# The first cross attention's key and weight products in the last block of the self-attention before it, one program for the whole kernel, and the end of a token loop written out

## The chip, the core and the metric

One core of a Trainium2 chip. The metric is device time in microseconds of one execution; for the kernel before it is the median of three runs. TensorE multiplies matrices and writes PSUM, VectorE, ScalarE and GpSimd work element by element, and SyncE issues the transfers. GpSimd touches no PSUM here.

## What is computed

Two decoder layers on 2 sequences of 1024 tokens, width 256, with a context of 77 rows. The parts that matter are the first layer's self-attention (16 heads of 64, softmax over the queries), its cross-attention (16 heads, keys and values from the context and one null row) and its quantised feed-forward, each followed by a residual and a layer norm, and then the second layer:

```python
x = _layernorm(x + _L0_attn_ref(x, ...))
x = _layernorm(x + _L0_xattn_ref(x, ctx_768, mask, ...))
x = _layernorm(x + _L0_ffn_ref(x, w1, w2))
x = _layernorm(x + _L1_attn_ref(x, ...))
x = _layernorm(x + _L1_xattn_ref(x, ctx_768, ...))
x = _layernorm(x + _L1_ffn_ref(x, ...))

def _L0_xattn_ref(x, context, mask, g_norm, null_kv, Wq, Wkv, Wout, g_out):
    x = layer_norm(x, g_norm)
    q = x @ Wq
    k, v = jnp.split(context @ Wkv, 2, axis=-1)      # 16 heads of 64, a null row ahead of each
    sim = einsum('bhid,bhjd->bhij', q, k) * scale     # hidden context rows masked
    out = einsum('bhij,bhjd->bhid', softmax(sim), v) @ Wout
    return layer_norm(out, g_out)
```

## The kernel before, in words

Stages follow one another: `self_attention_0` in a program block of its own, then a second block with `token_stage_0` (the rest of layer 0 and the start of the second self-attention), the attention of layer 1 and `token_stage_1`. At the end of the first block the engines wait for each other (line 365), and SyncE waits for its last stores.

**The self-attention.** `self_attention_0` runs over 16 blocks m, a pair of heads of one sequence each, and in a block over four pairs of key tiles; a step i handles tiles 2i and 2i + 1. TensorE has, by hand: `score(2i)`, some of the twelve `project` units of block m + 1, `score(2i + 1)`, then `weigh` of the two tiles of the step before. A `score` waits until VectorE's `masked` (line 555) has taken both maxima of the tile before, since both use the same PSUM tile `ps_s`. ScalarE takes the exponentials (line 513), VectorE scales the values (`scale_v`, lines 561 and 567), and after a block ScalarE's `take_out` copies the result, which SyncE stores to `heads_d`. The last block, m = 15, has no `project` of a next one. PSUM is full: `ps_s` has four banks, `ps_o` and `ps_p` two each. When the last projections have left `ps_p`, GpSimd clears the value operand `vbd` (line 153).

**The folding.** The cross-attention has so few context rows that its weights are multiplied together first: per head pair the keys and values of the context (line 1120, items 0 to 15, keys and values in turn), per pair and half of the width the key side times Wq (line 1127, 16 items, into `keep.wk0`), and 20 products of the value side and Wout (line 1137, into `keep.vw0`). VectorE takes the keys (line 1431) and half of the key-side products (line 1435), ScalarE the rest (lines 1316, 1320, 1324). Four PSUM banks go round. The operand `kbd`, which VectorE clears (line 1412), holds the keys on a block diagonal. All of it is at the start of `token_stage_0`: 32 items and three of the 20 in turn 0, the others in turns 1 and 2.

**The token loop.** `token_stage_0` handles 16 tiles of 128 tokens in turns u = 0 to 19; a step with lag k handles tile u - k in turn u: output projection of the heads (`out_projection`, line 1147) at lag 0, cross `scores` (line 1172) at lag 1, `weigh` (line 1192) at lag 2, the quantised feed-forward's first product at lag 3 (`turn_x2`, `hidden`), its second, the tile's output and `values` at lag 4 (`turn_hidden`, `feed_forward`, `turn_x3`, `values`). The order of each engine within a turn is fixed by the engine's `turn` function. In turn 0 VectorE's `residual_1` of tile 0 waits for the output projection and for GpSimd's `add_bc` (line 1599). In the last turns the next attention's four projections (`nxt.project`, line 672) and its first two score products (`nxt.score`, line 689) are placed between the steps:

```python
if u == NT + 1:
    pe.wait_ge(pt_out, NT * NW)
    pe.wait_ge(xnt_out, NT)
    nxt.project(pe, 0)
    nxt.project(pe, 1)
if u == NT + 2:
    nxt.score(pe, 0)
if u == NT + 3:
    nxt.score(pe, 1)
```

`weigh` and `feed_forward` use one PSUM bank, `ps_c`, in turn. When the last `weigh` is done and GpSimd is through with its turns, it clears two operands of the second folding (lines 837, 838).

Of the kernel before, what the change touches and what calls it, by code (L numbers as in the profile page):

```python
# [8 lines left out]
ALU = mybir.AluOpType  # L9
# [7 lines left out]
P = 128  # L17
# [54 lines left out]

class Room:
# [13 lines left out]
class FoldInputs:  # L87


    def __init__(self, t, src, name, pairs, null, rooms=None):  # L90
# [5 lines left out]
        if null:  # L96
            self.nul = t.sb(name + "_nul", [P, 2])
            self.gain = t.sb(name + "_gain", [P, D])
            self.last = t.sb(name + "_last", [P, pairs, 1])
            self.folded = t.sem(name + "_folded")  # L100
        else:
            self.nul = None
# [27 lines left out]
class CrossStart:  # L130


    def __init__(self, nc, t, src, base):
        self.vbd = Room(nc, base, nc.sbuf_usable_end).sb("x0_vbd", [P, NP0, B, 2 * P + 2 * J0])
        self.mask = t.sb("x0_mask", [1, B, CTX], U8)
        self.hide0 = t.sb("x0_hide0", [1, B, J0])
        self.top = (nc.sbuf_usable_end - 16384) // 32 * 32
        self.heads = Room(nc, self.top, nc.sbuf_usable_end).sb("t0_heads", [P, 2, NP0, 2 * P])
        self.mask_in, self.hide_s = t.sem("x0_mask_in"), t.sem("x0_hide_s")
        self.v_clear = t.sem("x0_v_clear")  # L140
        self.heads_in = [t.sem("t0_heads_in_%d" % i) for i in range(2)]
        self.loads = [(self.mask[:], src["mask"], self.mask_in)]

    def load_heads(self, sp, keep, k):
        sp.dma_start(self.heads[:, 1 - k % 2], keep.heads_d[:, :, k * 2 * P:(k + 1) * 2 * P].rearrange("h p n -> p h n")).then_inc(self.heads_in[k % 2], 16)

    def hide_row(self, nc, pool):
        nc.gpsimd.memset(self.hide0[:, :, 0:1], 0.0)
        pool.wait_ge(self.mask_in, 16)
        nc.gpsimd.tensor_scalar(self.hide0[:, :, 1:J0], self.mask[:], -UNSEEN, UNSEEN, ALU.mult, ALU.add).then_inc(self.hide_s, 1)  # L150

    def clear(self, nc):
        nc.gpsimd.memset(self.vbd[:], 0.0).then_inc(self.v_clear, 1)  # L153
# [162 lines left out]
def self_attention_0(nc, keep, given, ffn, fold, ready, start, loads):  # L316
# [9 lines left out]
    with ExitStack() as stack:  # L326
        t = Tensors(nc, stack)
# [11 lines left out]
        ps_s = t.ps("a0_ps_s", [P, 2, S])  # L339
        ps_o = t.ps("a0_ps_o", [P, S])  # L340
        ps_p = t.ps("a0_ps_p", [P, S])
# [23 lines left out]
        with nc.Block() as block:  # L365

            @block.sync
            def _(sp):
                def store(m):
                    sp.wait_ge(done, m + 1)  # L370
                    sp.dma_start(keep.heads_d[m // B, :, m % B * S:(m % B + 1) * S], out_sb[:, m % 2]).then_inc(stored[m % 2], 16)

                def load(hp):
                    if hp >= 2:
                        sp.wait_ge(proj, (hp * B - 2) * PARTS)
                    dst, of, landed = given.pair_load(hp)
                    sp.dma_start(dst, of).then_inc(landed, 16)

                for dst, of, landed in loads:
                    sp.dma_start(dst, of).then_inc(landed, 16)  # L380
                for m in range(NB):
                    if m >= 1:
                        store(m - 1)
                    if m % B == 1 and m // B + 2 < NP0:
                        load(m // B + 2)
                    if m == 4:
                        ffn.exchange(sp)
                    if m == 10:
                        sp.wait_ge(ffn.done, 2)
                        for dst, of, landed in fold.late:  # L390
                            sp.dma_start(dst, of).then_inc(landed, 16)
# [3 lines left out]
                for i in range(2):  # L395
                    sp.wait_ge(stored[i], NB // 2 * 16)
# [1654 lines left out]
```

## Time and profile before

| what | us |
|---|---|
| median of three runs | 1037.0 (1036.07 to 1038.57) |
| the profiled execution, as a run | 1039.72 |
| its span in the profile | 1037.9 |
| first block (self-attention), about | 0 to 498 |
| first score product of the token loop | 522.5 |
| last output of the token loop transposed | 833.3 |

In the rows, a line is that of the kernel before; a timeline merges instructions of one kind, "x" is their count, and the bracket at the end tells how long the engine had been idle and what ended that. Matmuls are pipelined and a duration contains the pipeline's tail, so that work is best read from start to start; each fp32 matmul shows as two instructions. PEclk is the granted clock of TensorE, 1.00 for 2.4 GHz and 0.50 for 1.2 GHz.

### The profile page before, as it was taken

The numbers are of one execution on the slowest core, as the hardware profiler recorded it, in microseconds if no ns is written. First come the engines' busy times: TensorE is split into PE (matmuls) and PEld (weight loads), VectorE is DVE, ScalarE is ACT, GpSimd is POOL, SyncE is SP. The second block draws the span as 40 slices with busy tenths as digits, with TensorE's granted clock in tenths as the row PEclk, the third lists the DMA queues.
The fourth block names the chain that finished last, engine by engine and source line by source line (L and its number), as shares of the span: only waits on it lengthen the run. The fifth ranks groups of instructions, "written<-read, shape, count | busy, mean of one in ns | idle before, by whom it ended". The sixth has DMA issues, their size and how long they took to land.

```text
span 1037.9 us, 14162 instructions
## 1 busy us (share of the span) xinstructions
PE 984.7 (95%) x4804; PEld 608.5 (59%) x4820; DVE 612.8 (59%) x1760; ACT 534.4 (51%) x1348; POOL 209.7 (20%) x371
## 2 busy tenths in 40 slices
PE   7999999999999999997899999999998789989997
PEld 4444444444444444442677777777775466867885
DVE  2557454566455555454444888888886434456776
ACT  1555555555555555554354666675765222344552
POOL 0300000000000000010123343434432111125664
PEclk9999999999999999998999999999999989999999
DMA  9210100001013100001210112102001040101100
GB/s 331 95 37 21 36 21 18 24 21 36 21 36 82 36 21 21 1 21 62 85 51 15 38 51 72 51 1 72 1 12 51 0 147 21 46 31 37 41 31 31
DMA packets 25307, 47.40 MB, mean 46 GB/s; under 512 B 2301, under 2 KB 15764, under 8 KB 24340
## 3 DMA queue, kind: packets, MB, share of 16 engines
q1 hardware_dynamic: 25236, 46.50, 13.5%
q8 instruction: 39, 0.64, 0.3%
q14 instruction: 32, 0.26, 0.1%
HBM read 31.80 MB, written 14.68 MB: 45 GB/s over the span
## 4 chain that ended last, share of the span: by engine, by line
PE 46%; DVE 3%; ACT 1%; POOL 1%; issue 1%; POOLq 0%
PE t_ps_c L1192 7%; PE t_ps_w L1172 5%; PE t_ps_a L1147 5%; PE t_ps_o L1771 3%; PE t_ps_s L1753 3%; PE a_ps_s L689 3%; PE a_ps_o L710 3%; PE t_ps_w L1180 2%; PE t_ps_f L1788 2%; PE t_ps_x L1243 1%; PE t_ps_c L1227 1%; PE t_ps_h L1211 1%; PE a_ps_t L701 1%; PE t_ps_s L1761 1%; PE t_ps_h L1137 1%
## 5 line engine op out<-in xcount | busy, mean ns | idle before, releaser
L555 DVE CUSTOM_DVE_ANT_0 a_probs<-a_ps_s,a_hide 128x1024 f32<-128x1024 f32 (+7 forms) x256 | 183.8, 755 | 206.9 <-PE a_ps_s L437 206.9
L513 ACT ACTIVATE a_probs<-a_probs,a_negmax 128x1024 f32<-128x1024 f32 (+7 forms) x256 | 196.2, 768 | 212.6 <-DVE a_negmax L555 212.6
L437 PE MATMUL a_ps_s<-a_q_t,a_k_t 64*128 64x512 f32 (+3 forms) x768 | 160.5, 522 | 10.1 <-DVE a_negmax L555 10.1
L453 PE MATMUL a_ps_o<-a_probs,a_v_s 128*64 128x512 f32 (+3 forms) x768 | 140.3, 501 | 1.4 <-DVE a_v_s L567 1.2
L415 PE MATMUL a_ps_p<-a_xt,a_w 128*128 128x512 f32 x256 | 124.8, 621 | 7.4 <-DMA a_xt<-in_xt 6.4
L437 PEld LDWEIGHTS a_ps_s<-a_q_t,a_k_t 64*128 64x128 f32 x768 | 61.6, 187 | 83.1 <-issue 39.7
L453 PEld LDWEIGHTS a_ps_o<-a_probs,a_v_s 128*64 128x64 f32 x768 | 48.7, 137 | 85.3 <-issue 77.0
L415 PEld LDWEIGHTS a_ps_p<-a_xt,a_w 128*128 128x128 f32 x256 | 45.8, 193 | 82.6 <-issue 73.8
L153 POOL MEMSET x_vbd<- 128x6592 f32 x1 | 5.6, 5597 | 425.5 <-DVE a_v L546 425.5
L422 PEld LDWEIGHTS a_ps_p<-a_w,a_xt 128*128 128x128 f32 x512 | 60.8, 192 | 19.4 <-issue 19.4
L1172 PE MATMUL t_ps_w<-k_wk,t_nt 128*128 128x390 f32 (+1 forms) x192 | 70.6, 517 | 1.4 <-ACT t_nt L1328 1.3
L1192 PE MATMUL t_ps_c<-k_vw,t_pt 128*128 128x256 f32 (+1 forms) x320 | 71.8, 379 | 0.0
L1340 ACT ACTIVATE t_pr<-t_ps_w,t_mx 128x78 f32<-128x78 f32 x256 | 60.2, 334 | 17.5 <-DVE t_mx L1470 17.2
L1147 PE MATMUL t_ps_a<-k_wc,t_heads 128*128 128x256 f32 x256 | 61.5, 386 | 4.2 <-PEq L365 4.2
L422 PE MATMUL a_ps_p<-a_w,a_xt 128*128 128x128 f32 x512 | 64.1, 278 | 0.0
L1192 PEld LDWEIGHTS t_ps_c<-k_vw,t_pt 128*128 128x128 f32 (+1 forms) x320 | 59.6, 190 | 7.4
L1147 PEld LDWEIGHTS t_ps_a<-k_wc,t_heads 128*128 128x128 f32 x256 | 48.6, 194 | 14.8 <-issue 5.0
L1605 POOL TENSOR_TENSOR t_pr<-t_pr,t_rsm 128x624 f32<-128x624 f32 x32 | 39.3, 1229 | 84.8 <-DVE t_rsm L1479 83.0
L1172 PEld LDWEIGHTS t_ps_w<-k_wk,t_nt 128*128 128x128 f32 x192 | 35.2, 190 | 28.3 <-issue 13.0
L513 ACT ACTIVATION_READ_ACCUMULATOR a_probs<-a_probs,a_negmax 128x1 f32 x256 | 48.0, 187 | 0.0
L1825 ACT ACTIVATE t_pr<-t_ps_s,t_mx 128x77 f32<-128x77 f32 x128 | 31.1, 326 | 30.4 <-DVE t_mx L1858 29.4
L1594 POOL TENSOR_TENSOR t_rstd<-t_ve,k_neghalf 128x1 f32<-128x1 f32 x80 | 44.1, 552 | 6.3
(222 smaller groups left out, 1492.6 us busy)
## 6 DMA issues: line engine op xcount, KB each, us to landing
d_heads<-a_out SPq DMA_DIRECT2D x16, 512.0 KB, 2.8
t_heads<-d_heads SPq DMA_DIRECT2D x8, 1024.0 KB, 5.4
a_w<-in_a_w SPq DMA_DIRECT2D x8, 384.0 KB, 3.8
x_wkv<-in_w_t SPq DMA_DIRECT2D x2, 1024.0 KB, 11.9
t_xb<-in_x SPq DMA_DIRECT2D x8, 256.0 KB, 5.6
d_x<-t_x SPq DMA_DIRECT2D x4, 512.0 KB, 6.8
a_xb<-d_x SPq DMA_DIRECT2D x2, 1024.0 KB, 8.5
d_x<-a_x SPq DMA_DIRECT2D x16, 128.0 KB, 1.7
```

The lines of the kernel that those rows point to most:

```text
L415: mm = pe.matmul(ps_p[:, at], w[:, hp % 2, which, e, :], xt[:, e, b * S + half * HALF:b * S + (half + 1) * HALF], start=e == 0, stop=e == ...
L422: mm = pe.matmul(ps_p[:, tile * P:(tile + 1) * P], xt[:, e, tok:tok + P], w[:, hp % 2, V, e, :], start=e == 0, stop=e == DC - 1)
L437: mm = pe.matmul(ps_s[:, h, lo:hi], k_t[rows, m % 2, q0:q0 + P], q_t[rows, m % 2, lo:hi], start=True, stop=True)
L453: mm = pe.matmul(ps_o[rows, lo:hi], v_s[:, j % PB, rows], probs[:, j % PB, h, lo:hi], start=j == 0, stop=last)
L513: nc.scalar.activation(probs[:, j % PB, h, kt * P:S], probs[:, j % PB, h, kt * P:S], ACT.Exp, bias=negmax[:, m % 2, j, h:h + 1], scale=-1. ...
L555: nc.vector.tensor_tensor_reduce(probs[:, j % PB, h, q0:S], ps_s[:, h, q0:S], hide[:, 0:S - q0], -1.0, 3.4e38, ALU.add, ALU.min, negmax[:, ...
L1147: mm = pe.matmul(ps_a[:, 0:D], hb[:, 1 - t // L, p, t % L * P:(t % L + 1) * P], keep.wc[:, p, :], start=p == 0, stop=p == NP0 - 1)
L1172: mm = pe.matmul(ps, nt[:, t % 2, e, :], keep.wk0[:, b, e, cols], start=e == 0, stop=e == DC - 1)
L1192: mm = pe.matmul(ps_c[:, 0:D], pt[0:w, t % 2, i, :], keep.vw0[0:w, n // (NT // B), i, :], start=i == 0, stop=i == len(BLK) - 1)
L1340: ins = nc.scalar.activation(pr[:, t % 2, (h + k) * J0:(h + k + 1) * J0], ps[:, k * J0:(k + 1) * J0], ACT.Exp, bias=mx[:, t, h + k:h + k + 1])
L1594: nc.gpsimd.tensor_tensor(rstd[:, k, t, :], ve[:, k, t, :], keep.neghalf[:], ALU.pow).then_inc(rstd_s[k], 1)
L1605: nc.gpsimd.tensor_tensor(v, v, rsm[:, t, heads].rearrange("p (h o) -> p h o", o=1).broadcast_to([P, H0 // 2, J0]), ALU.mult).then_inc(prn, 1)
```

## The change

The whole kernel is one program block: no engine waits for all others between the self-attention and the token loop, and each later step waits for what it needs. A class `Folding0` takes the place of `CrossStart` and of the folding code in `token_stage_0`. Its items are three key groups (three head pairs at a time, six matmuls, two copies each), 13 key-side products, two value groups, a key-side product, the last value group, two key-side products, then the 20 value-side products as before. In block m = 15, items 4p to 4p + 3 are put behind the two score products of pair p, two behind each; the output projection of tile 0 and items 16 to 18 come ahead of the last two `weigh`, items 19 to 21 behind. They go through the two banks of `ps_p`; the value-side products have those of `ps_o` too. Two steps of the order of waits: GpSimd's first memsets of the token stage, ahead of its first `add_bc`, wait for the last `weigh` of the self-attention; VectorE takes items 18 and 20 behind `residual_1` of tile 0. `kbd` lies in the second half of `vw0`, and GpSimd clears it and writes the null keys and values. In the token loop the turns end with u = 16, and what is left is written out, step by step, for each engine; the last `weigh` has a bank of its own (`cross`). The diff, without changes of indentation:

```diff
+class Folding0:
+    BLK = blocks_of(W0)
+    GROUP = 3
+    ITEMS = ([("k", 0), ("k", 1), ("k", 2)] + [("w", i) for i in range(13)]
+             + [("v", 0), ("v", 1), ("w", 13), ("v", 2), ("w", 14), ("w", 15)]
+             + [("vw", i) for i in range(B * len(BLK))])
+    BY_DVE = [kind == "k" or kind == "w" and n % 2 == 0 for n, (kind, _) in enumerate(ITEMS)]
...
+    def bank(self, n):
+        return self.first[n % 2] if n < self.N_VW else self.second[(n - self.N_VW) % 4]
...
+    def out_projection(self, pe, n):
+        pe.wait_ge(self.scored[0], self.scored[1])
+        pe.wait_ge(self.keep_in, self.rest)
+        pe.wait_ge(self.heads_in[0], 16)
+        for half in range(2):
+            self.project_heads(pe, n, half)
...
+    def hide_keys(self, sp):
+        sp.wait_ge(self.hide_s, 1)
+        self.taken(sp, 9)
+        self.taken(sp, 10)
...
+            if 2 <= n < self.N_VW:
+                self.taken(pe, n - 2)
+            if self.N_VW <= n < self.N_VW + 2:
+                pe.wait_ge(self.done[0], self.done[1])
+            if n >= self.N_VW + 2:
+                self.taken(pe, n - 4)
...
 # self_attention_0, SyncE
+            start.load_heads(sp, 0)
+            sp.wait_ge(qk_out, NB * 4)
+            start.load_x(sp, 0)
+            start.hide_keys(sp)
                 store(NB - 1)
-                for i in range(2):
-                    sp.wait_ge(stored[i], NB // 2 * 16)
-                sp.wait_ge(ready.keep_in, ready.rest)
+            sp.wait_ge(stored[1], NB // 2 * 16)
 # TensorE
+                late = m == NB - 1
+                if i == NB * PAIRS:
+                    start.out_projection(pe, 0)
+                    start.tensor(pe, 16, 19)
                     if i < NB * PAIRS:
                         score(2 * i)
+                    if late:
+                        start.tensor(pe, 4 * p, 4 * p + 2)
...
                         score(2 * i + 1)
+                    if late:
+                        start.tensor(pe, 4 * p + 2, 4 * p + 4)
                     if i > 0:
                         weigh(2 * i - 2)
                         weigh(2 * i - 1)
+            start.tensor(pe, 19, start.N_VW)
 # GpSimd
+            start.clear_keys(pool)
                 pool.wait_ge(proj, NB * PARTS)
                 pool.wait_ge(qk_out, NB * 4)
                 pool.wait_ge(v_out, NB * 2)
-                start.clear(nc)
+            start.clear_values(pool)
 # ScalarE: the same places behind the exponentials, then
+            start.scalar(act, 16, 19)
                 take_out(NB - 1)
+            start.scalar(act, 19, start.N_VW)
 # VectorE: behind scale_v, and behind the second maxima
+                if m == NB - 1:
+                    start.vector(dve, 4 * p, 4 * p + 2)
                     masked(2 * i + 1, 0)
                     masked(2 * i + 1, 1)
+                if m == NB - 1:
+                    start.vector(dve, 4 * p + 2, 4 * p + 4)
...
 # token_stage_0, TensorE, turn 0
-                    fold_all(0, N_VW - NP0)
+                    start.tensor(pe, first, first + 4)
                     at(turn_queries, 0)
-                    fold_all(N_VW - NP0, N_VW + 3)
+                    start.tensor(pe, first + 4, first + 5)
...
             turns(turn)
+            last(weigh, 15)
+            last(turn_hidden, 13)
+            pe.wait_ge(pt_out, NT * NW)
+            pe.wait_ge(xnt_out, NT)
+            nxt.project(pe, 0)
+            last(turn_x2, 14)
+            last(feed_forward, 13)
+            last(hidden, 14)
+            last(turn_x3, 13)
+            nxt.project(pe, 1)
+            last(values, 13)
+            pe.wait_ge(normed[CN], NT)
+            nxt.project(pe, 2)
+            last(turn_hidden, 14)
+            nxt.project(pe, 3)
+            last(turn_x2, 15)
+            last(hidden, 15)
+            last(feed_forward, 14)
+            nxt.score(pe, 0)
+            last(turn_x3, 14)
+            last(values, 14)
+            last(turn_hidden, 15)
+            last(feed_forward, 15)
+            nxt.score(pe, 1)
+            last(turn_x3, 15)
+            last(values, 15)
...
 # VectorE, turn 0
                     at(residual_1, 0)
-                    take(0, 4)
+                    start.vector(dve, 16, start.N_VW)
                     at(x1_of, 0)
-                    take(4, 8)
                     at(queries_of, 0)
-                    take(8, N_VW)
...
             turns(turn)
+            last(x2_of, 14)
+            last(quantise_x2, 14)
+            last(cross_stats, 15)
+            last(cross_norm, 15)
+            last(residual_2, 15)
+            last(x2_stats, 15)
+            last(residual_3, 13)
+            last(x2_of, 15)
+            last(hidden_max, 14)
+            last(x3_of, 13)
+            last(round_hidden, 14)
+            last(quantise_hidden, 14)
+            last(quantise_x2, 15)
+            last(residual_3, 14)
+            last(hidden_max, 15)
+            last(x3_of, 14)
+            last(round_hidden, 15)
+            last(quantise_hidden, 15)
+            nxt.masked(dve, 0)
+            last(residual_3, 15)
+            last(x3_of, 15)
             nxt.masked(dve, 1)
 # GpSimd
+            pool.wait_ge(start.weighed[0], start.weighed[1])
+            pool.wait_ge(start.v_clear, 3)
             nc.gpsimd.memset(nrm[:, :, D - 1:D], 1.0).then_inc(ones, 1)
             nc.gpsimd.memset(x3[:, :, 3:4], 1.0).then_inc(ones, 1)
             nc.gpsimd.memset(nxt.hide[:, 0:S - P], 0.0).then_inc(nxt.zeros, 1)
...
```

## Rows read from the trace of the kernel before

**Rows 1.** Busy time by stretch: length; PE, PEld, DVE, ACT, POOL; clock, DMA
```profile
460.00:498.00 38.00, 24.74 (x116) 8.64 (x112) 15.99 (x46) 16.46 (x38) 5.60 (x1) 0.91 0.17 56
522.00:780.00 258.00, 254.52 (x1287) 195.56 (x1299) 195.74 (x580) 162.49 (x425) 99.43 (x184) 1.00 0.12 39
780.00:838.00 58.00, 42.54 (x187) 27.04 (x189) 33.46 (x91) 21.73 (x46) 12.16 (x20) 0.89 0.10 31
```

**Rows 2.** Waits of TensorE, 455 to 545: us in total, times, longest
```profile
PE a_ps_s L437 <- DVE a_negmax L555: 8.3, 4, 2.5
...
PE t_ps_a L1147 <- PEq L365: 4.2, 1, 4.2
...
PE a_ps_o L453 <- DVE a_v_s L567: 1.0, 1, 1.0
```

**Rows 3.** Timeline of TensorE, first seam: start, us, operation, [idle before, releaser]
```profile
465.74 0.49 PE L437 MATMUL a_ps_s<-a_q_t,a_k_t 64*128 64x128 f32 x4 [2.46 <-DVE a_negmax L555]
466.36 3.45 PE L453 MATMUL a_ps_o<-a_probs,a_v_s 128*64 128x128 f32 x12
...
481.81 0.92 PE L437 MATMUL a_ps_s<-a_q_t,a_k_t 64*128 64x384 f32 x4 [1.93 <-DVE a_negmax L555]
482.66 2.15 PE L453 MATMUL a_ps_o<-a_probs,a_v_s 128*64 128x384 f32 x12
...
498.31 5.12 PE L1147 MATMUL t_ps_a<-k_wc,t_heads 128*128 128x256 f32 x16 [4.18 <-PEq L365]
503.26 0.69 PE L1120 MATMUL t_ps_c<-x_ctx_t,x_wkv 96*128 96x156 f32 x4
...
511.75 0.69 PE L1127 MATMUL t_ps_c<-x_kbd,x_wq_t 128*128 128x312 f32 x2
...
522.53 4.35 PE L1172 MATMUL t_ps_w<-k_wk,t_nt 128*128 128x468 f32 x12
526.72 3.62 PE L1147 MATMUL t_ps_a<-k_wc,t_heads 128*128 128x256 f32 x16
```

**Rows 4.** Timeline of VectorE, first seam
```profile
463.31 1.22 DVE L555 CUSTOM_DVE_ANT_0 a_probs<-a_ps_s,a_hide 128x1024 f32<-128x1024 f32 x1 [1.49 <-PE a_ps_s L437]
...
504.49 0.61 DVE L1431 COPY x_kbd<-t_ps_c 64x154 f32<-64x154 f32 x2
...
512.47 0.48 DVE L1435 TENSOR_SCALAR k_wk<-t_ps_c 128x312 f32<-128x312 f32 x1 [0.41 <-PE t_ps_c L1127]
```

**Rows 5.** Timeline of GpSimd, first seam
```profile
461.96 5.60 POOL L153 MEMSET x_vbd<- 128x6592 f32 x1 [425.48 <-DVE a_v L546]
...
502.06 0.73 POOL L1599 TENSOR_TENSOR t_xb<-t_xb,k_rows 128x256 f32<-128x256 f32 x1 [2.89 <-DMA t_xb<-in_x]
```

**Rows 6.** Busy time by stretch, one microsecond behind the first long wait
```profile
468.00:469.00 1.00, 1.00 (x6) 0.12 (x2) 0.00 (x0) 0.00 (x0) 0.00 (x0) 0.50 0.00 0
```

**Rows 7.** Timeline of TensorE, second seam
```profile
792.86 3.60 PE L672 MATMUL a_ps_s<-k_x3t,k_wqk 128*128 128x512 f32 x8
...
802.22 4.49 PE L1192 MATMUL t_ps_c<-k_vw,t_pt 128*128 128x256 f32 x20
...
813.09 0.28 PE L1202 MATMUL t_ps_x<-k_ident_b,t_xq 128*128 128x128 bf16 x2
...
820.77 3.81 PE L689 MATMUL a_ps_s<-k_x3t,a_q_t 128*128 128x512 f32 x8
...
833.32 0.69 PE L1237 MATMUL t_ps_x<-k_ident,t_x 128*128 128x128 f32 x2 [6.14 <-DVE t_x L1447]
```

**Rows 8.** Timeline of VectorE, second seam
```profile
806.75 0.43 DVE L1440 BATCH_NORM_STATS2 t_st<-t_ps_c 128x6 f32<-128x256 f32 x1 [1.63 <-PE t_ps_c L1192]
...
810.43 0.41 DVE L1447 TENSOR_SCALAR t_x<-t_r,t_mv,t_rstd 128x256 f32<-128x256 f32 x1 [0.93 <-POOL t_rstd L1594]
...
829.32 3.95 DVE L1447 TENSOR_SCALAR t_x<-t_r,t_mv,t_rstd 128x256 f32<-128x256 f32 x1 [0.93 <-POOL t_rstd L1594]
```

**Rows 9.** Timeline of GpSimd, second seam
```profile
830.29 2.83 POOL L838 MEMSET x_vbd<- 128x3280 f32 x1
```

More of the change, by code:

```diff
@@ L152, in clear @@
-    def clear(self, nc):
-        nc.gpsimd.memset(self.vbd[:], 0.0).then_inc(self.v_clear, 1)
+        self.x_in = [t.sem("t0_x_in_%d" % i) for i in range(2)]
+        self.outp = t.sem("t0_outp")
+        self.loads = [(self.mask[:], given.mask, self.mask_in)]
+        self.early_lo = nc.sbuf_base
+        self.early = Room(nc, self.early_lo, self.top)
+        self.xb_place = self.early.at
+        self.xb = self.early.sb("t0_xb", [P, G, D])
+        self.x = given.x
+        with ExitStack() as stack:
+            p = Tensors(nc, stack)
+            p.ps("t0_ps_below", [P, 3, 512])
+            self.ps_a = p.ps("t0_ps_a_0", [P, 512])
@@ new lines, in use, with count, taken @@
+    def use(self, ps_o, ps_p, done, projected):
+        self.first = (ps_p[:, 0:512], ps_p[:, 512:S])
+        self.second = (ps_o[:, 0:512], ps_o[:, 512:S]) + self.first
+        self.done, self.projected = done, projected
+    def bank(self, n):
+        return self.first[n % 2] if n < self.N_VW else self.second[(n - self.N_VW) % 4]
+    def count(self, n):
+        return sum(d == self.BY_DVE[n] for d in self.BY_DVE[:n + 1])
+    def taken(self, engine, n):
+        engine.wait_ge(self.by_v if self.BY_DVE[n] else self.by_a, self.count(n))
@@ L924, in scalar, with token_stage_0 @@
                 self.nc.scalar.copy(self.keep.vw1[0:rows, b, i, :], bank[0:rows, 0:D]).then_inc(self.by_a, 1)
-def token_stage_0(nc, t_, src, keep, given, start, late_lo, early_lo, later, block):
+def token_stage_0(nc, t_, src, keep, ready, start, late_lo, later, block):
     ident, ident_b = keep.ident, keep.ident_b
@@ L1596, in add_bc @@
             def add_bc(n, t):
+                if n == 0:
+                    pool.wait_ge(ready.keep_in, ready.rest)
                 if t % L == 0:
@@ L1619, in _, with last @@
             nc.gpsimd.memset(nxt.hide[:, 0:S - P], 0.0).then_inc(nxt.zeros, 1)
+            def last(step, n, *more):
+                step(n, n % G, *more)
             turns(turn)
+            last(rstd_of, 15, CN)
+            last(rstd_of, 15, X2N)
+            for n in (13, 14, 15):
+                last(rstd_of, n, X3N)
             pool.wait_ge(o_s, NT)
@@ L1985, in program @@
+            keep.x3t = t.sb("k_x3t", [P, DC, TOK])
+            keep.vw1v = t.sb("k_vw1v", [P, NT, D])
+            late_lo = nc.sbuf_base
+            attn, folding, rest = token_stage_0(nc, t, src, keep, ready, start, late_lo, cross_1, block)
             token_stage_1(nc, t, src, keep, out, rest, attn, folding, block)
```

879 lines of the change are left out of this document (450 added, 429 removed).

## The prediction, made before the changed kernel ran

> **What bounds the kernel now.** I read the busy time of each engine by stretch first [rows 1]. Between 522 and 780 us TensorE has no idle time to speak of; idle time lies at two seams. From 460 to 498 it is busy 24.74 of 38 us, from 780 to 838 it is busy 42.54 of 58; no other engine is full there (VectorE 15.99 and 33.46). So both seams are chains in which TensorE waits for somebody; after them TensorE sets the time again, and what a seam gives up reaches the end. Then the waits around the first seam [rows 2]: four waits of a score product for the masked maxima of the one before it, 8.3 us in all, one of 1.0 us for the scaled values, and 4.2 us at the border between the two blocks, where TensorE waits for the last head pair's copy, its store and the other engines. Last the TensorE timeline [rows 3]: the last block (m = 15) has no projection of a next one to put between its two score products of a pair, so the maxima are waited for in the open. After 2.46 us of idle time the granted clock is 0.50, the level of 1.2 GHz [rows 6], and twelve weighing products take 3.45 us instead of 2.15; after the border sixteen output products take 5.12 us against 3.62 later [rows 3]. The wait of 1.93 us in the same block left no such mark: the twelve products right behind it are the 2.15 us ones.
>
> **The change, first seam.** From the end of the last block's first score product (465.74 - 2.46 = 463.28) to the first score product of the token stage (522.53) TensorE spends 59.25 us [rows 3]. Idle: 8.3 + 1.0 + 4.2 = 13.5 [rows 2]. Lower clock: three falls of about 1.5 us each (3.45 - 2.15 = 1.3, and some of the score product behind it; a second one like it after the next wait, 2.2 us; 5.12 - 3.62 = 1.5) [rows 3] = 4.5. The rest, 41.3 us, is work at 2.4 GHz. The change does the same work: 16 key and value products of 0.53 us and 16 weight products (503.26 to 511.75 for the first 16, as much again behind them [rows 3]) go from behind the border to m = 15 and its end. Two more value-weight products precede the first score product, and are missing behind it, where TensorE was the bound too: no difference.
>
> What waiting is left I walk through. Pair 0: two key groups of three pairs (12 instructions, 1.6 us each) fill the 2.46 us gap and overrun it by 0.8. VectorE must scale the values first (to 466.3) and then copy two groups of 64x462 twice each. This shape isn't in the trace. The near rows are 64x154 (0.61 for two) and a masked maximum over 128x1024 (1.22 for one) [rows 4]; on the line between them a half takes 0.6, a group 1.2, which I take (bounds 0.6 and 2.5 for a group). The third key group needs the first one's bank, free at 467.5, and the first weight product the second's, at 468.7: 0.9 us of waiting. The masked maxima of the second tile come 2.5 us later than before, but no product asks for them sooner than 471.5, behind the weighing products. Pairs 1 to 3: two weight products (1.05) stand in gaps of 2.2, 1.9 and 1.7, so 1.15 + 0.85 + 0.6 are left, and 0.5 + 0.3 + 0.1 for the product behind, whose bank is evicted only after the scaled values. Together 0.9 + 2.6 + 0.9 = 4.4. After that tile 0's output products, the value groups and one weight product stand ahead of the last two weighings; these cover the 1.0 us wait, and the store of the last heads, which nobody needs before tile 8. The heads of the first two tiles are of batch 0 and were stored one block sooner.
>
> One new wait. Weight product 13 is evicted by VectorE, behind the residual of tile 0 in its queue; the residual waits for GpSimd's bias sum, and GpSimd now waits for the very last weighing, at about 504.3, then clears three constants (0.9, estimated by the rate of the 5.60 us memset for 904 elements, and a start), adds (0.73) [rows 5]; then VectorE has the residual and its statistics (1.1) and the eviction (0.48 [rows 4]), with four hand-overs of 0.06: 3.45 us. Weight product 14 needs that bank. One value group (1.06) lies beside it: 2.4 us idle. By the fall after 2.46 us, and none after 1.9, I count one fall of the clock behind it, 1.5. ScalarE's and GpSimd's own evictions and copies (the null keys and values are now GpSimd's) end before anybody asks. The clearing of the key operand, 2496 elements against 6592 in 5.60 us [rows 5], so 2.1, moves from VectorE behind the border to GpSimd early in the kernel, where GpSimd stands idle: nothing. SyncE now waits for two weight evictions, about 485, ahead of the last store, which isn't ready before 505: nothing.
> Sum: -13.5 - 4.5 + 4.4 + 2.4 + 1.5 = **-9.7**. Ends: -6.7 if six of the eight waits in m = 15 are half a microsecond longer; -13.6 if the new wait and its fall of the clock don't show.
>
> GpSimd clears the value operand from 461.96 for 5.60 us [rows 5], and the key copies now run beside its end; in the drain a VectorE scaling that takes 0.41 lasts 3.95 beside GpSimd's memsets [rows 8, 9]. The Trainium skill (SBUF — State Buffer, SBUF: two separate sides) has VectorE and GpSimd hold a shared port pair in turn, for a whole instruction, when VectorE is in a two-port mode. By this rule alone the first key copy would start at 467.6, not 466.3, and the sum would be 1.3 worse. The same skill (VectorE: DVE Perf Modes, Why PSUM operands drop a tier) says that a copy out of PSUM can't be in that mode.
> Beside the 5.60 us memset the masked maximum at 463.31, which reads PSUM, took 1.22 us for 1024 elements [rows 4], and nothing of a lock shows in it; by this row the key copies aren't held, and the 1.3 stays out of the sum.
>
> **The change, drain.** Turn by turn, the kernel before puts two projections and the feed-forward steps of tiles 13 and 14 ahead of the last weighing (792.86 to 802.22) [rows 7]. Written out, the last weighing starts at 792.86 and ends 4.3 later, 9.4 us sooner. Its normalised result takes 3.7 us from the first statistics (806.75) to the scaling (810.43) [rows 8]: 802 now, as VectorE has residual 13 first. Then VectorE does the maximum of hidden 14 (1.2) and tile 13's output (0.4) before rounding: 804.4. TensorE waits for that tile's transpose from 801.0 to 804.4, with three projections behind it that could have run: 3.4 us idle, a fall of the clock by the rows above, +1.5. Then transpose 0.2, values 0.9, hidden transpose 0.45 and three projections of 1.72 (3.60 for two with the pipeline's tail [rows 7]): the transpose of tile 15 comes at 811.2 instead of 813.09. From there to the last output's transpose it was 20.2 us (833.32) [rows 7], with the second score product of the next attention (820.77, 3.65) ahead of the last hidden transpose; it now stands behind the last feed-forward, so 16.6. The 3.95 us scaling [rows 8] stays: GpSimd's memsets still stand right behind the last reciprocal root. Gain 1.9 + 3.65 = 5.5, less 1.5: **-4.0**. Ends: 0, if the VectorE order costs tile 15 more than I see; -6.5, without the fall and with the clock up again for the last values.
>
> Sum -9.7 - 4.0 = -13.7. The profiled execution has a span of 1037.9, and 1039.72 as a run, 1.8 outside the span and 2.7 above the median of the three runs, 1037.0; the difference is taken off the median: **1023.3**.
>
> **Rivals.** (1) Only the first seam pays: in the drain TensorE stands before tile 13's transpose with projections queued behind it, and VectorE serves tiles 14 and 15 alternately; if that stretches the way of tile 15 by 4 us the drain gives 0: 1037.0 - 9.7 = 1027.3. For it: 3.4 us of idle time by my own walk. Against: 9.4 us of head start. (2) The falls of the clock don't come, and the new wait is half hidden: two falls 3.0, half the wait 1.2, the last values at full clock 1.0, so 1037.0 - 13.7 - 5.2 = 1018.1. For it: 1.93 us without a fall [rows 3]. Against: both idle times come out at 2.4 us or more. (3) The change does little of what it says: evictions in VectorE's and ScalarE's queues, which now also hold the maxima and exponentials, delay these so much that the products fill gaps and open others; only the border's 4.2 us and the fall behind it are saved, and half of the drain: 1037.0 - 4.2 - 1.5 - 2 = 1029.3. Against: around m = 15 VectorE is busy 15.99 of 38 us [rows 1]. (4) Slower: the eight short waits in m = 15 hold the clock at 1.2 GHz through 42 us of products, at up to 42 us. It decides once some 16 us of work at full speed are done at half: 1040 and more. Against: 1.93 us in the same block left the clock up [rows 3], and mine are shorter.
>
> **How the numbers follow.** My forecast with its own terms (1020 to 1026) 0.52, (1) 0.18, (2) 0.15, (3) 0.11, (4) and others like it 0.04. For eight in ten the range goes from the lower part of (2) to the upper part of (1), with the eviction bound: 1017.5 to 1029. A measurement can tell 0.2%, 2.1 us: faster has all but (4) and a sliver of (3), 0.94; same 0.02; slower 0.04.
>
> **What would show it.** Right: no idle time of 4 us at the border; weighing products of m = 15 all near 2.15 us; the first score product of the token stage near 51 us after the end of m = 15's first one, with one wait of 2 to 2.5 us on a weight eviction shortly before; in the drain the last weighing straight behind turn 16, an idle time of about 3.4 us before tile 13's transpose, and the last output's transpose 4 us sooner relative to it; steady turns unchanged in length. Wrong: a granted clock of 0.50 inside m = 15; score products that wait for maxima longer than 1.2 us; a weight product waiting long for VectorE in m = 15; or a steady turn that changes its length.

## The result, and the profile after

| | median, us | runs | ratio to the kernel before, 95% interval |
|---|---|---|---|
| before | 1037.78 | 4 (1036.07 to 1039.38) | |
| changed | **1024.82** | 4 (1023.1 to 1026.37) | 0.9866 [0.9842, 0.9889] |
| changed, a second time (`after_again`) | 1024.76 | 5 (1023.88 to 1028.07) | 0.9882 [0.9862, 0.9902] |

The quotients of the medians, 0.9875 and 0.9885, lie inside the two intervals. The forecast was 1023.3 in a range of 1017.5 to 1029. The profiled execution of the changed kernel has a span of 1023.4, against 1037.9: 14.5 us less. By the working it would have been 1037.9 - 13.7 = 1024.2. To see where they went, I cut each trace at points that both kernels have: A, the end of the first score product of block m = 15; B, the start of the second score product of the token stage; C, the place where turn 16 ends (the first projection before, the last weighing after); D, the transpose of the last output (the last of [rows 7]).

| trace | start to A | A to B | B to C | C to D | D to end |
|---|---|---|---|---|---|
| before | 463.3 | 74.4 | 255.2 | 40.5 | 204.6 |
| before, a second trace (`before_again`) | 460.4 | 71.5 | 255.1 | 40.6 | 204.8 |
| changed | 461.3 | 65.3 | 255.3 | 36.8 | 204.6 |

The steady turns and the rest are the same to 0.2 us. The first seam gave 9.1 us and the drain 3.6. The 2.0 us ahead of A aren't the change's, as the second trace of before shows; and in that second trace the seam is 2.9 shorter too, by two falls of the clock that did not come. More on both below.

Busy time of each engine by stretch, of the changed kernel (columns as in [rows 1]):

```profile
460.00:498.00 38.00, 35.04 (x177) 19.30 (x176) 19.89 (x54) 16.21 (x40) 6.01 (x3) 1.00 0.15 50
498.00:514.00 16.00, 13.84 (x66) 9.97 (x65) 3.19 (x9) 6.57 (x14) 3.94 (x9) 0.89 0.35 119
...
768.00:826.00 58.00, 46.29 (x200) 28.99 (x199) 33.78 (x93) 23.94 (x49) 12.76 (x21) 0.91 0.16 54
```

Around m = 15 TensorE is now busy 35.04 of 38 us, at a clock of 1.00; before it was 24.74 at 0.91 [rows 1]. The waits of TensorE from 455 to 545, to be held against [rows 2]:

```profile
PE a_ps_p L277 <- DVE k_wk L311: 2.5, 2, 2.2
PE a_ps_s L627 <- DVE a_negmax L762: 2.0, 3, 0.9
PE t_ps_w L1321 <- ACT t_nt L1466: 0.9, 1, 0.9
PE a_ps_p L272 <- DVE x_kbd L307: 0.5, 1, 0.5
```

The border's 4.2 us and the 1.0 for the scaled values are gone, 8.3 us for maxima have become 2.0, and the forecast wait on a weight eviction is there, 2.16 us. In the timeline of TensorE:

```profile
465.56 1.33 PE L272 MATMUL a_ps_p<-x_ctx_t,x_wkv 96*128 96x156 f32 x8 [0.48 <-DVE x_kbd L307]
...
467.60 2.15 PE L643 MATMUL a_ps_o<-a_probs,a_v_s 128*64 128x128 f32 x12
...
489.95 1.32 PE L277 MATMUL a_ps_p<-x_kbd,x_wq_t 128*128 128x312 f32 x4
491.19 2.16 PE L643 MATMUL a_ps_o<-a_probs,a_v_s 128*64 128x256 f32 x12
...
493.28 3.72 PE L209 MATMUL t_ps_a<-k_wc,t_heads 128*128 128x256 f32 x16
...
506.21 1.54 PE L277 MATMUL a_ps_p<-x_kbd,x_wq_t 128*128 128x312 f32 x4 [2.16 <-DVE k_wk L311]
...
513.16 4.35 PE L1321 MATMUL t_ps_w<-k_wk,t_nt 128*128 128x468 f32 x12
```

The weighing products behind the first key groups take 2.15 us, not 3.45, and tile 0's output products 3.72, not 5.12 [rows 3]. Who made the 2.16 us is told by VectorE and GpSimd:

```profile
464.23 2.60 DVE L307 COPY x_kbd<-a_ps_p 64x462 f32<-64x462 f32 x4
...
504.69 0.42 DVE L1574 TENSOR_TENSOR t_r<-t_ps_a,t_xb 128x256 f32<-128x256 f32 x1 [11.64 <-POOL t_xb L1744]
...
505.71 0.45 DVE L311 TENSOR_SCALAR k_wk<-a_ps_p 128x312 f32<-128x312 f32 x1
```

```profile
460.03 5.59 POOL L239 MEMSET x_vbd<- 128x6592 f32 x1 [130.34 <-DVE a_v L753]
...
502.94 0.84 POOL L1766 MEMSET a_hide<- 128x896 f32 x1
503.86 0.72 POOL L1744 TENSOR_TENSOR t_xb<-t_xb,k_rows 128x256 f32<-128x256 f32 x1
```

GpSimd is free after the last weighing, clears, adds; then VectorE does the residual it had waited for through 11.64 us, and only behind that the eviction. The drain, on TensorE:

```profile
781.94 4.48 PE L1341 MATMUL t_ps_w<-k_vw,t_pt 128*128 128x256 f32 x20
...
793.27 0.44 PE L1390 MATMUL t_ps_x<-k_ident,t_x 128*128 128x128 f32 x2 [2.78 <-DVE t_x L1569]
793.55 3.27 PE L883 MATMUL a_ps_s<-k_x3t,k_wqk 128*128 128x512 f32 x4
...
801.76 0.27 PE L1351 MATMUL t_ps_x<-k_ident_b,t_xq 128*128 128x128 bf16 x2
802.88 1.04 PE L1360 MATMUL t_ps_h<-k_w1q,t_xqt 128*128 128x512 bf16 x4 [0.84 <-ACT t_xqt L1470]
...
818.78 0.69 PE L1390 MATMUL t_ps_x<-k_ident,t_x 128*128 128x128 f32 x2 [3.13 <-DVE t_x L1569]
819.93 2.07 PE L1396 MATMUL t_ps_x<-k_wvo,k_x3t 128*128 128x256 f32 x4 [0.46 <-ACT k_x3t L1489]
822.51 1.94 PE L912 MATMUL a_ps_t<-k_ident,a_pr 128*128 128x128 f32 x8 [0.51 <-issue]
```

The last weighing stands straight behind turn 16, TensorE idles before tile 13's transpose and runs most of the projection behind it at half the clock (0.50 from 794 to 797; 3.27 us for four instructions that take 1.88 or 1.94 elsewhere), and the last output is still waited for, 3.13 us instead of 6.14 [rows 7].

### The profile page after: what moved, and what is told of

Same layout as the page of the kernel before. It is cut to its first block, busy times and chain, and to the rows that moved or that the text cites. A ratio compares the mean times of both kernels' runs of the same rounds, so it can differ in the third digit from the quotient of the medians.

```text
span 1023.4 us, 14153 instructions
## 1 busy us (share of the span) xinstructions
PE 984.0 (96%) x4820; PEld 606.7 (59%) x4820; DVE 606.7 (59%) x1747; ACT 532.3 (52%) x1336; POOL 213.2 (21%) x376
## 3 DMA queue, kind: packets, MB, share of 16 engines
q1 hardware_dynamic: 25236, 46.50, 13.5%
## 4 chain that ended last, share of the span: by engine, by line
PE 88%; issue 5%; DVE 4%; POOL 2%; ACT 1%; DMA 1%; POOLq 0%; SPq 0%; DVEq 0%
PE a_ps_s L627 14%; PE a_ps_o L643 12%; PE a_ps_p L605 11%; PE t_ps_c L1341 6%; PE a_ps_p L612 6%; PE t_ps_w L1321 6%; PE t_ps_a L209 4%; PE t_ps_o L1925 3%; PE t_ps_s L1907 3%; PE a_ps_o L921 3%; PE a_ps_s L900 3%; PE t_ps_w L1329 2%; PE t_ps_f L1942 2%; PE t_ps_x L1396 2%; PE t_ps_c L1378 1%
## 5 line engine op out<-in xcount | busy, mean ns | idle before, releaser
L643 PE MATMUL a_ps_o<-a_probs,a_v_s 128*64 128x512 f32 (+3 forms) x768 | 138.0, 494 | 0.2 <-DVE a_v_s L774 0.2
L1341 PE MATMUL t_ps_c<-k_vw,t_pt 128*128 128x256 f32 x300 | 67.3, 379 | 0.0
L1341 PEld LDWEIGHTS t_ps_c<-k_vw,t_pt 128*128 128x128 f32 x300 | 55.9, 190 | 7.0
```

Source lines behind the costliest of these rows:

```text
L643: mm = pe.matmul(ps_o[rows, lo:hi], v_s[:, j % PB, rows], probs[:, j % PB, h, lo:hi], start=j == 0, stop=last)
L1341: mm = pe.matmul(cross(n), pt[0:w, t % 2, i, :], keep.vw0[0:w, n // (NT // B), i, :], start=i == 0, stop=i == len(BLK) - 1)
```

## Experiments

Theory: both seams pay, each by what its own walk says, and what is left of them are two queue orders (GpSimd's and VectorE's at the first seam, TensorE's in the drain) and the scaling that lies beside GpSimd's clearings. The rivals are the prediction's. The numbers of a stretch come from the trace of that run, from A, B, C or D as above. The runs were made in three series, with the kernel before in each (medians 1036.72, 1035.33 and 1036.84 us); a single edit moves the ratio by little more than its interval, so the stretch in the trace, of one execution, tells where the time went, and the ratio is the check on it. The changed kernel itself was timed for the result and in the first of these series only. Against its ratios, 0.9866 and 0.9882, the gain is 1.2 to 2.9 us for `e3` and `e6`, 2.6 to 4.2 for `e4` and 3.3 to 5.0 for `e9`, where the stretches below give 4.0, 3.4, 4.8 and 4.8.

**The drain put back** (`e1_old_drain`; beside it the changed kernel once more).

```diff
             turns(turn)
-            last(weigh, 15)
-            last(turn_hidden, 13)
...
+                if u == NT + 1:
+                    pe.wait_ge(pt_out, NT * NW)
+                    pe.wait_ge(xnt_out, NT)
+                    nxt.project(pe, 0)
+                    nxt.project(pe, 1)
...
```

> The changed kernel, unaltered, as the reference on this chip for the runs beside it. Both theories: about 13 us faster than the kernel before (ratio 0.9866 so far); from the end of the last block's first score product to the token stage's first score product 51.9 us, from the last weighing of the token stage to the last output's transpose 36.8 us.

> The changed kernel with the drain put back turn by turn, as it was before. My theory: the drain has given 3.6 us (36.84 against 40.46 us from the place of turn 16's weighing to the last output's transpose), so this is 3.6 us slower than the changed kernel, about 1028.4, and the first seam keeps its 51.9 us. Rival 1 (only the first seam pays): same time as the changed kernel, 1024.8. Rival 3 (the seam gives little): most of the 13 us goes, 1034.

Measured: 1028.11, ratio 0.9907 [0.989, 0.9924], 3.35 us above the changed kernel's 1024.76 on the same chip. A to B 65.3, C to D 40.5. Both seams pay, the drain 3.4 to 3.7 of it; rival 1 falls, and rival 3 with it.

**The border put back, the block left full** (`e5_border`).

```diff
-                if i == NB * PAIRS:
-                    start.out_projection(pe, 0)
-                    start.tensor(pe, 16, 19)
...
-            start.tensor(pe, 19, start.N_VW)
+            pe.wait_ge(stored[1], NB // 2 * 16)
+            start.out_projection(pe, 0)
+            start.tensor(pe, 16, start.N_VW)
...
```

> The changed kernel, with the key and weight products still in the last block, but TensorE waiting at the border for the store of the last heads, and tile 0's output products, the value products and the last three weight products behind it. My theory: the filled block keeps most of the gain. Back come 1.0 us (scaled values), 4.2 us (border) and 1.5 (a fall of the clock); away go the 2.16 us wait of weight product 14 and its fall of the clock (1.5), as the bias sum is done by then: 3.0 us slower than the changed kernel, 1027.8, bounds +1 and +6.7. Rival (the border was the whole gain, the filled block gives nothing): +9, 1034.

Measured: 1027.36, ratio 0.9904 [0.9886, 0.9921], 2.6 us above the changed kernel; A to B 67.75 instead of 65.3, 2.4 more. One row of TensorE:

```profile
498.82 5.20 PE L209 MATMUL t_ps_a<-k_wc,t_heads 128*128 128x256 f32 x16 [3.74 <-DMA d_heads<-a_out]
```

The store is waited for and the clock falls behind it (5.20 against 3.72), but the 2.16 us wait has gone; two waits on ScalarE's value copies (0.7 and 0.4 us) have come. The 1.0 us wait for the scaled values doesn't come back: the filled block covers it. So 2.4 of the seam's 9.1 us are the order of the work around the border (its wait and fall come back, the new wait and its fall go), and the rest is the full block.

**The new wait, from VectorE's side** (`e2_w13_first`) **and from GpSimd's** (`e6_bias_first`).

```diff
+                    start.vector(dve, 16, 19)
                     at(residual_1, 0)
-                    start.vector(dve, 16, start.N_VW)
+                    start.vector(dve, 19, start.N_VW)
```

> The changed kernel with VectorE's eviction of weight product 13 put ahead of the residual of tile 0 in its queue. My theory: the wait of 2.16 us of weight product 14 and the fall of the clock behind it (1.5) are on the path; product 15 then waits some 0.8 us for ScalarE's copy of the last value group, and the queries' transpose some 0.4 for tile 0's normalised queries (end 509.6 in the trace of after): 2.5 us faster than the changed kernel, 1022.3, and the first score product of the token stage at 49.4 us instead of 51.9. Rival (the normalised queries of tile 0 set the score product anyway): no change, 1024.8.

```diff
-                at(add_bc, 0)
+                if u > 0:
+                    at(add_bc, 0)
...
+            pool.wait_ge(start.v_clear, 3)
+            add_bc(0, 0)
             pool.wait_ge(start.weighed[0], start.weighed[1])
-            pool.wait_ge(start.v_clear, 3)
```

> The changed kernel with GpSimd's bias sum of tile 0 ahead of its wait for the last weighing. My theory: the eviction of weight product 13 was late only because the residual ahead of it waited for this sum, and the sum for the last weighing; now the residual is done near 498, so weight product 14 finds its bank free. As with the eviction put first: 3.0 to 3.2 us less up to the first score product of the token stage, 1021.2. Rival (the residual can't start sooner, its output products or GpSimd's roots hold it): no change, 1024.8.

Measured: 1021.25, ratio 0.9849 [0.9828, 0.987], and 1020.06, 0.9854 [0.9834, 0.9873]. A to B 62.25 and 61.9, that is 3.1 and 3.4 less; the timed gain of the first is 3.5. Two rows of TensorE with the eviction first:

```profile
505.18 0.79 PE L277 MATMUL a_ps_p<-x_kbd,x_wq_t 128*128 128x312 f32 x2 [0.40 <-ACT x_vbd L328]
...
510.28 4.35 PE L1321 MATMUL t_ps_w<-k_wk,t_nt 128*128 128x468 f32 x12
```

A wait of 2.16 us has become one of 0.40, and no clock falls. The wait and its fall were worth 3.5 us (3.1 and the 0.40 that is left), and were on the path. Either queue order undoes them; with GpSimd's, tile 0's normalised queries are also done 1.7 us earlier than with VectorE's, and that is worth the other 0.3.

**Projections first in the drain** (`e3_projects_first`).

```diff
-            last(turn_x3, 13)
             nxt.project(pe, 1)
-            last(values, 13)
             pe.wait_ge(normed[CN], NT)
             nxt.project(pe, 2)
+            last(turn_x3, 13)
+            last(values, 13)
```

> The changed kernel with the second and third projection put ahead of tile 13's transpose in TensorE's drain. In the trace of after TensorE stands 2.78 us before that transpose and runs the projection behind it at 1.2 GHz, while tile 15's quantised values lie ready from 796.35 and are transposed only at 801.76. My theory: the wait and the fall of the clock (1.3 us) go, all later steps move by 4.1 us: 1020.7, bounds -2.5 and -5. Rival (VectorE and ScalarE set the drain: the wait shows up again further down): within 1 us of the changed kernel, 1024.8.

Measured: 1020.49, ratio 0.9854 [0.9836, 0.9872]. C to D 32.9 instead of 36.8. The idle time at tile 13 and its fall of the clock are gone, tile 15's quantised values are transposed 15.85 us behind C instead of 19.82, and the 4.0 us stay saved to D. The ratio alone, 0.9854 against 0.9866 and 0.9882, would not have told so much. VectorE and ScalarE didn't set this part; TensorE's order did.

**The clearings later** (`e4_clear_later`) **and the scaling in another form** (`e9_other_form`).

```diff
-            pool.wait_ge(o_s, NT)
+            pool.wait_ge(normed[X3N], NT)
             folding.clear_operands()
```

> The changed kernel with GpSimd's two clearings of the next folding's operands put behind the scaling of tile 15 (they wait for it, not for the last weighing). My theory: the scaling takes 3.95 us instead of 0.41 only because these clearings run beside it; without them TensorE's wait of 3.13 us before the last output's transpose goes and the clock doesn't fall behind it (2 us at 818 to 824): 4.5 us faster than the changed kernel, 1020.3, bounds -3 and -5.5. Rival (the scaling is long for another reason, or the score product and ScalarE are late anyway): 1024.8.

```diff
-                norm_apply(X3N, n, t, r3[:, t % 2, :], x3[:, t, 4:D + 4])
+                if n < NT - 1:
+                    norm_apply(X3N, n, t, r3[:, t % 2, :], x3[:, t, 4:D + 4])
+                else:
+                    dve.wait_ge(rstd_s[X3N], n + 1)
+                    nc.vector.scalar_tensor_tensor(x3[:, t, 4:D + 4], r3[:, t % 2, :], mv[:, X3N, t, 0:1],
+                                                   rstd[:, X3N, t, :].broadcast_to([P, D]), ALU.subtract, ALU.mult).then_inc(normed[X3N], 1)
```

(`norm_apply` is a tensor-scalar; tile 15 alone gets the other form)

> The changed kernel; only the scaling of tile 15 in the drain is issued as another VectorE instruction (a scalar-tensor-tensor with the reciprocal root broadcast along the row, instead of a tensor-scalar); GpSimd's two clearings stay where they are, beside it. Theory A: VectorE is held only in the forms that work from SBUF alone at the fast rate (tensor-scalar, cast); this form then takes about 0.48 us beside the clearings, as the residual of the same size does alone, and the gain of the run with the later clearings comes here too: 4.5 to 5.7 us faster than the changed kernel. Theory B: anything that VectorE reads and writes in SBUF is slow beside GpSimd's clearings; the scaling stays near 3.95 us and the time at that of the changed kernel, ratio 0.987.

Measured: 1019.34, ratio 0.9841 [0.9825, 0.9857], and 1020.21, 0.9834 [0.9811, 0.9856]. The scaling of tile 15 on VectorE and what GpSimd did, in the changed kernel:

```profile
814.77 3.95 DVE L1569 TENSOR_SCALAR t_x<-t_r,t_mv,t_rstd 128x256 f32<-128x256 f32 x1 [0.94 <-POOL t_rstd L1737]
```

```profile
814.68 1.12 POOL L1048 MEMSET x_kbd<- 128x1232 f32 x1
815.75 2.83 POOL L1049 MEMSET x_vbd<- 128x3280 f32 x1
```

with the clearings later:

```profile
813.79 0.41 DVE L1569 TENSOR_SCALAR t_x<-t_r,t_mv,t_rstd 128x256 f32<-128x256 f32 x1 [0.93 <-POOL t_rstd L1737]
```

and in the other form, with the clearings where they were:

```profile
814.68 0.49 DVE L1675 SCALAR_TENSOR_TENSOR t_x<-t_r,t_mv,t_rstd 128x256 f32<-128x256 f32 x1 [0.93 <-POOL t_rstd L1742]
```

```profile
814.59 1.12 POOL L1048 MEMSET x_kbd<- 128x1232 f32 x1
```

Theory A: the same bytes, written beside the same clearing, take 0.49 us instead of 3.95, so it isn't traffic but the form of the instruction that is held. From C to D it is 33.4 and 33.5 instead of 36.8, and behind D another 1.3 to 1.5 us, as the clock no longer falls there. That second part varies: from D to the end the seven traces that wait 3.13 us at D take 203.7 to 205.1 us, the three that don't 203.1 to 203.4. The Trainium skill (SBUF — State Buffer, Who interferes with whom) says which VectorE instructions take the pair of ports shared with GpSimd: copies, casts and scalings from SBUF can, and one with two SBUF inputs meets only a GpSimd instruction that reads SBUF. The runs agree: 3.95 us and 0.49 beside clearings that only write.

**The cast of the identity** (`e8_cast_later`, `before_again`).

```diff
     def take_queries(self, nc, dve, bank, keep):
...
-        nc.vector.tensor_copy(keep.ident_b[:], keep.ident[:])
...
+                if i == 5:
+                    nc.vector.tensor_copy(keep.ident_b[:], keep.ident[:])
```

> The changed kernel with VectorE's cast of the identity moved from about 29 us, where it lies beside GpSimd's multiplication of 4.5 us, to the sixth pair of key tiles (near 65 us), where GpSimd is idle. In seven traces it ended each time within 0.1 us of the end of that multiplication, and took 2.04 to 3.34 us. Theory A (held until GpSimd's instruction ends): it takes 0.3 us or less there, TensorE's wait for the second tile's maxima (0.60 to 1.82 us in the seven traces) goes, 0.6 to 1.2 us faster than the changed kernel. Theory B (the cast is slow by itself): it takes 2 us or more wherever it stands, and the time doesn't change.

> The kernel before, unaltered, for a second trace of its first stage. In its first trace VectorE's cast of the identity took 3.34 us at 28.87, beside a GpSimd multiplication of 4.52 us, and TensorE waited 1.82 us and then ran at 1.2 GHz; in five traces of changed kernels the same cast took 2.16 to 2.68, the wait was 0.65 to 1.16 and the clock stayed up, and the first stage was 2 us shorter. Theory: that is chance in the landing of a load and not the change, so the second trace may show it smaller, with the last block starting near 459.3 us instead of 461.3. Rival: it belongs to the kernel before, and shows again with 1.8 us and a fall of the clock.

In the first trace of the kernel before, VectorE, GpSimd and then TensorE near 30 us:

```profile
28.87 3.34 DVE L240 CAST k_ident_b<-k_ident 128x128 bf16<-128x128 f32 x1
```

```profile
27.60 4.52 POOL L123 TENSOR_TENSOR x_wq_t<-x_wq_t,x_gain 128x2048 f32<-128x2048 f32 x1 [16.70 <-DMA x_wq_t<-in_wq_t]
```

```profile
32.68 2.52 PE L437 MATMUL a_ps_s<-a_q_t,a_k_t 64*128 64x384 f32 x8 [1.82 <-DVE a_negmax L555]
```

With the cast moved (VectorE), and in the second trace of before (TensorE):

```profile
66.56 0.22 DVE L780 CAST k_ident_b<-k_ident 128x128 bf16<-128x128 f32 x1
```

```profile
31.48 1.77 PE L437 MATMUL a_ps_s<-a_q_t,a_k_t 64*128 64x384 f32 x8 [0.60 <-DVE a_negmax L555]
...
462.88 0.49 PE L437 MATMUL a_ps_s<-a_q_t,a_k_t 64*128 64x128 f32 x4 [2.46 <-DVE a_negmax L555]
463.50 2.16 PE L453 MATMUL a_ps_o<-a_probs,a_v_s 128*64 128x128 f32 x12
```

The cast takes 0.22 us alone; beside the multiplication it ends when that ends, 2.0 to 3.3 us later, depending on when the load lands that GpSimd waits for. So theory A holds for the cast. Its gain doesn't: TensorE waits 0.60 us for the maxima in this run too, as it does in the second trace of before with a cast of 2.04; and 1023.33, ratio 0.9866 [0.9843, 0.9889], can't be told from the changed kernel. A later load makes it cost something: up to 0.6 us more of waiting in the other traces of the changed kernels (0.65 to 1.18), 1.2 us and a fall of the clock in the first trace of before. Nor does this run's trace give a price, since it has a fall of the clock in turn 16 (B to C 256.8) and none behind the 2.78 us before tile 13's transpose (C to D 35.1). `before_again` took 1034.37. The 2.0 us ahead of A are chance, not the change.

The same trace brought what I had not looked for: behind the 2.46 us wait in m = 15 the weighing products took 2.16 us, not the 3.45 of the first trace [rows 3]. The waits are the same in both traces (8.3, 4.2 and 1.0 us), the clock is not.

**All together** (`e7_all`): the edits of `e6`, `e3`, `e4` and `e8`, and the feed-forward of tile 14 ahead of the hidden product of tile 15.

```diff
-            last(hidden, 15)
             last(feed_forward, 14)
+            last(hidden, 15)
             nxt.score(pe, 0)
```

> Four edits together on the changed kernel: the bias sum of tile 0 ahead of GpSimd's wait (3.4 us from the trace), the second and third projection ahead of tile 13's transpose (4.0), the clearings behind the last scaling (5.7), the cast of the identity later (0.9); and, new, the feed-forward of tile 14 ahead of the hidden product of tile 15, which fills that product's wait of 0.84 us (0.8). Theory: all five lie at different places on the path and add up: 14.8 us less than the changed kernel, about 1009, ratio 0.974 to the kernel before. Rival (the three edits of the drain share one wait): at most 10 us less, 1014.

Measured: **1012.08**, ratio 0.9765 [0.9742, 0.9787], the fastest of all, 12.7 us below the changed kernel's median in the result and 10.5 to 12.1 by the ratios; expected were 14.8 and a ratio of 0.974, just outside the interval. The profiled execution took 1014.5, and its span is 10.8 us shorter than the changed kernel's: A to B 61.9 (3.4 less) and C to D 28.7 (8.1 less: 4.0, 3.4 and the 0.8 of the swap, so that the edits of the drain do add up); behind D 1.2 less. A lies 0.6 us later, so the moved cast shows no gain there, and 1.5 us are lost in turn 16, where B to C is 256.8 instead of 255.3; on TensorE:

```profile
772.31 2.04 PE L1330 MATMUL t_ps_w<-k_ident,t_pr 128*128 128x128 f32 x10 [1.08 <-POOL t_pr L1751]
...
774.56 5.27 PE L1342 MATMUL t_ps_c<-k_vw,t_pt 128*128 128x256 f32 x20
```

In the changed kernel the same two steps, behind a wait of the same 1.08 us, take 1.31 and 4.48. This execution has a fall of the clock there that the other had not. Of all thirteen traces only this one and that of `e8_cast_later` have it (1.95 and 5.36 there), the two with the cast moved; whether the moved cast brings it or it is chance, no run here shows.

## Why the prediction held, point by point

**The idle time of the first seam**, 13.5 us: right, and the same in both traces of before.

**What is left of it in m = 15**, forecast 4.4: measured 2.9. For the maxima 0.95 + 0.68 + 0.42 = 2.05 us against 2.6, since two weight products take 1.25 us there rather than 1.05 and so cover more of a gap; at the key groups 0.48 against 0.9; behind the evictions 0.34 against 0.9. The copies of the key groups, which the trace before didn't show, were taken at 0.6 us each and are 0.65 (2.60 for four).

**The new wait**, forecast 2.4: 2.16, with the queue that was named (GpSimd's clearing and sum, the residual, then the eviction), and the fall of the clock behind it, forecast at 1.5. `e2_w13_first` prices both at 3.5, where the working had 3.9. The first token score product came 51.9 us behind A, forecast near 51.

**The work that moved**, put at nothing ("The change does the same work"): it takes longer where it now stands. A pair of weight products takes 1.25 us from start to start in m = 15 (489.95 to 491.19), against 1.05 behind the border in the kernel before (511.75 to 512.80). TensorE loads the weights of a product in an operation of its own (PEld). In m = 15 the first load of the pair starts with its product (489.94); behind the border it started 0.14 us ahead (511.61). A load takes 0.19 us, so the extra 0.20 fits a load that is no longer hidden; no run isolates this cause. Without idle time and without the falls of the clock TensorE's work from A to B is 57.8 us (`e6_bias_first`, which has no new wait) against 55.6 in the second trace of before: 2.2 us more. The idle time left, forecast at 4.4 + 2.4 = 6.8, is 5.0. These two misses nearly cancel, so that the seam's sum comes out as near as it does is partly luck.

**The clock in the seam**, forecast -4.5: for the first trace the size is right (4.6 by its rows), but as a kind the term was wrong: three falls that one execution had were booked as the kernel's. In the second trace of before only the border's is there (5.38 us for the sixteen output products). So the seam gave 9.1 us against the one trace and 6.2 against the other. The forecast of -9.7 is near the first. The working itself says that the profiled execution was 2.7 us slower than the median, and still takes this execution's falls off the median. The medians, 13.0 and 12.0 us apart in the two comparisons, lie between the differences of the spans, 14.5 by the first trace of before and 9.1 by the second, so neither trace stands for the typical execution.

**The shared port.** The key copies run from 464.23, beside the clearing that ends at 465.62, at 0.65 us each. They read PSUM and weren't held; the 1.3 us of the rule was rightly left out. The Trainium skill's limit on copies out of PSUM (VectorE: DVE Perf Modes, Why PSUM operands drop a tier) agrees with these rows.

**The drain**, forecast -4.0: 3.6 in the trace, 3.35 timed. The idle time before tile 13's transpose was forecast at 3.4 and is 2.78; the fall behind it (forecast 1.5) costs 1.7, 1.3 on the projection and 0.4 on the value products, and `e8_cast_later`, where it didn't come, is 1.7 us shorter from C to D (35.1). Tile 15's transpose comes 19.82 us behind C, forecast 18.34 and the fall of 1.5. From there to D it is 17.0 us instead of 16.6: the hidden product of tile 15 now waits 0.84 us for ScalarE's copy, as no feed-forward stands between them any more. That wait wasn't in the working.

**The scaling that stays**, 3.95 us: it stayed, and "nothing" was right as its share of the change. Its price, never asked for in the prediction, is the largest single one found here, 4.8 us by the traces (3.4 up to D and 1.4 behind it, the part that varies) and 2.6 to 5.0 by the ratios.

**The steady turns**: 255.3 us, as before.

**The rivals.** The first fell with `e1_old_drain`, the third with that run and with `e5_border`, where the full block alone kept 6.7 of 9.1 us (3.8 of 6.2 against the second trace of before). The second, that the falls don't come, didn't happen: the fall behind the new wait is in all seven traces that have that wait. But `before_again` and, in the drain, `e8_cast_later` show that such falls can stay away, so it was a fair rival. The fourth, a clock held down through m = 15, fell: 1.00 from 460 to 498.

## What to carry to other kernels

When work fills a stall, walk every queue that the moved work enters and look for an instruction there that waits for an engine just given a new wait: the 2.16 us wait here was of that kind, and a change of order in one queue, worth 3 us and more, undid it. Price moved work where it will stand, not where it stood: two weight products took 1.25 us between other products and 1.05 among their like. Where a small VectorE scaling or cast lasts until a GpSimd instruction ends, move GpSimd's work or issue the same arithmetic in a form that isn't held. Take the price of an idle time from a trace, but take the fall of the clock behind it as an event with a chance, and look at a second trace before you book it.

## What the runs showed of the hardware that I had not expected

- The clock did not follow the length of the wait. Behind 2.46 us of idle time it fell in one execution of the kernel before and not in the other; behind 1.82 us near 31 us it fell, behind 1.93 us in m = 15 it did not [rows 3]; behind 2.78 us before tile 13's transpose it fell in seven traces and not in an eighth (`e8_cast_later`); behind the wait of 1.08 us in turn 16 it fell in `e7_all` and `e8_cast_later` and stayed up in the other eleven traces. With `e3_projects_first` the products right behind an idle time of 3.13 us ran at full speed and the eight transposes 2.5 us later took 1.94 us, against 1.06 with `e4_clear_later`. What decides, these runs don't settle.
- A VectorE scaling issued 0.09 us after the first of two GpSimd clearings waited for both, 1.12 and 2.83 us, and ended 0.14 us after the second, not after the first.
- Two executions of the kernel before differ by 2.9 us ahead of A, by 2.9 from A to B, and by 5.4 in the span, by a held cast and by falls of the clock alone.
